# U as six products of rounded factors instead of two float32 products

## The edit

Each factor of U, the context rows `c_blk` and the transposed probabilities `p_t`, is rounded to float32r by ScalarE and its remainder taken by GpSimd. U is then hi x hi + lo x hi + hi x lo for both halves b of the keys: six rounds of four tiles. One of the four U banks instead of two goes through `u_whole` and GpSimd, three instead of two through VectorE. The stages of maximum, subtraction, normalization and projections move by one turn, U of half 1 moves to the next turn, and the PSUM banks are assigned anew. The staging tiles of the weights share memory with `p_sb` and `p_t`.

```diff
             def u_product(g, r):
-                wait(pe, pt_done[r], g, 1, 1)
+                wait(pe, p_lo_done[r], g, 1, 1)
...
-                for b in range(2):
+                factors = [(b, keys_part, probs_part) for b in range(2)
+                           for keys_part, probs_part in ((c_hi, p_hi), (c_lo, p_hi), (c_hi, p_lo))]
+                for n, (b, keys_part, probs_part) in enumerate(factors):
                     for c in range(CHUNKS):
                         rows = slice(BLK * c, BLK * (c + 1))
-                        last = nc.tensor.matmul(ps_r[0:DC, U_BANK[r][c], :], c_blk[g.parity][rows, r, b, :],
-                                                p_t[r][rows, b, :, :], start=(b == 0), stop=(b == 1))
-                        if b == 1:
+                        last = nc.tensor.matmul(ps_r[0:DC, U_BANK[r][c], :], keys_part[g.parity][rows, r, b, :],
+                                                probs_part[r][rows, b, :, :], start=(n == 0), stop=(n == 5))
+                        if n == 5:
                             last.then_inc(u_done[c], 1)
+            def blocks_high(g):          # ScalarE
...
+                nc.scalar.activation(c_hi[g.parity][:, :, :, :], c_blk[g.parity][:, :, :, :], ACT.Copy
+                                     ).then_inc(c_hi_done, 1)
+            def probs_high(g, r):        # ScalarE
+                wait(act, pt_done[r], g, 1, 1)
...
+                nc.scalar.activation(p_hi[r][:, :, :, :], p_t[r][:, :, :, :], ACT.Copy).then_inc(p_hi_done[r], 1)
+            def blocks_low(g):           # GpSimd
+                wait(pool, c_hi_done, g, 1, 1)
+                nc.gpsimd.tensor_tensor(c_lo[g.parity][:, :, :, :], c_blk[g.parity][:, :, :, :],
+                                        c_hi[g.parity][:, :, :, :].bitcast(F32), ALU.subtract).then_inc(c_lo_done, 1)
+            def probs_low(g, r):         # GpSimd
+                wait(pool, p_hi_done[r], g, 1, 1)
+                nc.gpsimd.tensor_tensor(p_lo[r][:, :, :, :], p_t[r][:, :, :, :], p_hi[r][:, :, :, :].bitcast(F32),
+                                        ALU.subtract).then_inc(p_lo_done[r], 1)
```

TensorE's list per turn:

```diff
-                at(n, 2, queries)
-                at(n, 7, quad, 3)
-                at(n, 3, project, 3)
-                at(n, 3, project, 2)
-                at(n, 3, project, 0)
-                at(n, 3, project, 1)
-                at(n, 3, project, 5)
-                at(n, 2, keys)
-                at(n, 7, rows_of)
-                at(n, 3, project, 7)
-                at(n, 4, scores, 1)
-                at(n, 5, u_product, 0)
-                at(n, 2, project, 6)
-                at(n, 6, quad, 0)
-                at(n, 2, project, 4)
-                at(n, 6, quad, 1)
-                at(n, 5, u_product, 1)
-                at(n, 3, scores, 0)
-                at(n, 6, quad, 2)
+                at(n, 7, quad, 2)
+                at(n, 6, u_product, 1)
+                at(n, 3, scores, 0)
+                at(n, 2, keys)
+                at(n, 7, quad, 3)
+                at(n, 2, project, 2)
+                at(n, 2, project, 3)
+                at(n, 2, project, 0)
+                at(n, 2, project, 1)
+                at(n, 2, project, 4)
+                at(n, 1, queries)
+                at(n, 2, project, 7)
+                at(n, 2, project, 6)
+                at(n, 7, rows_of)
+                at(n, 3, scores, 1)
+                at(n, 5, u_product, 0)
+                at(n, 6, quad, 0)
+                at(n, 6, quad, 1)
+                at(n, 2, project, 5)
```

GpSimd's list per turn:

```diff
+                at(n, 1, norm_root)
+                at(n, 6, u_low, 0)
+                at(n, 5, scale, 1)
+                at(n, 1, norm_scale)
+                at(n, 6, u_low, 1)
+                at(n, 5, probs_low, 0)
+                at(n, 4, scale, 0)
+                at(n, 1, queries_high)
+                at(n, 5, probs_low, 1)
+                at(n, 4, blocks_low)
+                at(n, 1, queries_low)
```

More of the change, by code:

```diff
@@ L38 @@
 LOOP = (DEPTH // 2, GROUPS // 2 - 1)
[L42 to L50, removed]
+PROJ = (2, 3, 0, 1, 4, 7, 6, 5)
+PROJ_BANK = (3, 2, 0, 1, 0, 0, 2, 1)
+U_BANK = ((1, 3, 2, 4), (1, 0, 3, 2))
+HIGH = (1, 2, 0, 3)
+LOW_DVE = (1, 2, 0)
+WHOLE = 3
+X_BANK, C_BANK, ROWS_BANK = 4, 4, 0
 class Turn:
@@ L122, in xattn_kernel @@
         u_sb = [sb(f"u_sb{i}", [P128, 2, HEADS, GTOK], F32R) for i in range(2)]
-        u_all = [sb(f"u_all{i}", [DC, BANK]) for i in range(2)]
+        u_all = sb("u_all", [DC, BANK])
         wq_hi = sb("wq_hi", [P128, HP, P128], F32R)
@@ L132, in xattn_kernel @@
         c_blk = [sb(f"c_blk{i}", [P128, GP, 2, DC]) for i in range(2)]
+        c_hi = [sb(f"c_hi{i}", [P128, GP, 2, DC], F32R) for i in range(2)]
+        c_lo = [sb(f"c_lo{i}", [P128, GP, 2, DC], F32R) for i in range(2)]
         ct_hi = [sb(f"ct_hi{i}", [DC, GTOK], F32R) for i in range(2)]
@@ L141, in xattn_kernel @@
         p_t = [sb(f"p_t{i}", [P128, 2, HEADS, BLK]) for i in range(2)]
+        p_hi = [sb(f"p_hi{i}", [P128, 2, HEADS, BLK], F32R) for i in range(2)]
+        p_lo = [sb(f"p_lo{i}", [P128, 2, HEADS, BLK], F32R) for i in range(2)]
         x_res = [sb(f"x_res{i}", [P128, 2, DQ]) for i in range(2)]
@@ L156, in xattn_kernel @@
         bet = sb("bet", [DQ, 1])
[L157 to L160, removed]
+        wq_sb, wk_sb, wv_sb = (p[:, :, :].rearrange("p h k -> p (h k)") for p in p_sb[0:3])
+        wk_sb, wv_sb = wk_sb[0:DC, :], wv_sb[0:DC, :]
+        wo_sb = p_t[0][:, :, :, :].rearrange("p b h q -> p (b h q)").rearrange("p (c d) -> p c d", d=DQ)
         wv_t = sb("wv_t", [P128, HP, DC])
@@ L184, in xattn_kernel @@
             for n in ("s_done", "max_done", "sub_done", "exp_done", "sum_done", "inv_done", "p_done", "pt_done"))
+        p_hi_done, p_lo_done = ([sem(f"{n}{r}") for r in range(GP)] for n in ("p_hi_done", "p_lo_done"))
         u_hi_done, u_all_done, u_lo_dve, u_lo_pool, u_moved = (
@@ L189, in xattn_kernel @@
         u_done = [sem(f"u_done{c}") for c in range(CHUNKS)]
-        late_done, late_out, soon_done, soon_out = (
-            sem(n) for n in ("late_done", "late_out", "soon_done", "soon_out"))
+        proj_done, proj_out = sem("proj_done"), sem("proj_out")
+        c_hi_done, c_lo_done = sem("c_hi_done"), sem("c_lo_done")
         xt_done, h_all_done, h_hi_done, h_lo_done = (
@@ L206, in proj_home @@
             return (q_sb, k_sb)[k // 4][g.parity][:, c:c + 2, :]
[L208 to L212, removed]
         def wait_proj_out(eng, k, g, ahead=0):
-            _, out_sem, per, place = proj_sems(k)
-            wait(eng, out_sem, g, per, per * ahead + place + 1)
+            wait(eng, proj_out, g, len(PROJ), len(PROJ) * ahead + PROJ.index(k) + 1)
         def u_chunk(u, g, r, c):
@@ L261, in move_thirds @@
             def move_thirds(g, r):
-                wait(sp, u_lo_dve[r], g, 2, 2)
-                wait(sp, u_lo_pool[r], g, 2, 2)
+                wait(sp, u_lo_dve[r], g, 3, 3)
+                wait(sp, u_lo_pool[r], g, 1, 1)
                 v = u_sb[g.parity][:, :, :, r * P128:(r + 1) * P128].bitcast(F32)
@@ L270, in next_blocks @@
             def next_blocks(g):
-                for c in range(CHUNKS):
-                    wait(sp, u_done[c], g, 2, -2)
+                wait(sp, c_lo_done, g, 1, -1)
                 load_blocks(g)
@@ L301, in turn @@
                 at(n, 6, move_thirds, 0)
-                if n.fixed is None or n.fixed >= 6:
-                    at(n, 4, next_blocks)
-                at(n, 6, move_thirds, 1)
+                if n.fixed is None or n.fixed >= 5:
+                    at(n, 3, next_blocks)
+                at(n, 6, load_residual)
                 if n.fixed is None or n.fixed >= 2:
                     at(n, 0, next_keys)
[L307 to L310, removed]
                 if n.fixed is None or n.fixed >= 1:
                     at(n, -1, next_x)
+                if n.fixed == 5:
+                    move_b()
+                at(n, 6, move_thirds, 1)
+                at(n, 7, store)
             run(sp, turn)
@@ L340, in queries_high @@
                 wait(pool, h_all_done, g, 1, 1)
-                wait(pool, late_done, g, len(LATE), -len(LATE) - 2)
+                wait(pool, proj_done, g, len(PROJ), -len(PROJ) - 4)
                 nc.gpsimd.tensor_tensor(h_hi[g.parity][:, :], h_all[g.parity][:, :], one[:, :].to_broadcast([DQ, GTOK]),
@@ L354, in scale, with u_low @@
                                         ALU.mult).then_inc(p_done[r], 1)
[L356 to L360, removed]
-            def turn(n):
[L363 to L368, removed]
+            def blocks_low(g):
[6 more added lines that the diff above has]
+                                        ALU.subtract).then_inc(p_lo_done[r], 1)
+            def u_low(g, r):
+                wait(pool, u_all_done[r], g, 1, 1)
+                wait(pool, u_hi_done[r], g, CHUNKS, HIGH.index(WHOLE) + 1)
+                nc.gpsimd.tensor_tensor(u_chunk(u_lo, g, r, WHOLE), u_all[:, :].rearrange("p (h q) -> p h q", q=BLK),
```

(183 more changed lines are left out.)

2 lines of the change are left out of this document (removed).

## What the kernel has to compute

```python
h = _layernorm(x, gamma, beta)
Q = (h @ Wq).reshape(B, NQ, N_HEADS, HEAD_DIM)
K = (context @ Wk).reshape(B, NC, N_HEADS, HEAD_DIM)
V = (context @ Wv).reshape(B, NC, N_HEADS, HEAD_DIM)
attn = jnp.einsum('bihd,bjhd->bhij', Q, K)
attn = jax.nn.softmax(attn, axis=-1) * scale
vals = jnp.einsum('bhij,bjhd->bihd', attn, V).reshape(B, NQ, INNER)
out = vals @ Wo + bo
return x + out
```

## Baseline

| | |
|---|---|
| time, median of 3 | 608.04 us |
| time of the profiled execution | 606.61 us |
| its span | 604.8 us |
| TensorE matmul busy | 568.8 us (94%) |
| VectorE busy | 458.5 us (76%) |
| ScalarE busy | 441.9 us (73%) |
| GpSimd busy | 398.1 us (66%) |
| chain that ended last | 90% TensorE; 21% of the span in the U matmuls (L704) |
| exponential, ScalarE L414, 128x1024 | 64 times, mean 1054 ns |
| cast of U, ScalarE L402, 96x512 | 256 times, mean 599 ns |

### Profiler output for the unedited kernel

One profiled execution on the slowest core, in us unless ns is written; L12 is line 12 of the kernel. 1 busy time (PEld: TensorE's weight loads), 2 busy tenths in 40 slices (PEclk: granted clock), 3 DMA queues, 4 the chain that ended last, 5 costly groups with the idle time before them and its releaser, 6 DMA issues.

```text
span 604.8 us, 21590 instructions
## 1 busy us (share of the span) xinstructions
PE 568.8 (94%) x8056; PEld 469.5 (78%) x8056; DVE 458.5 (76%) x682; ACT 441.9 (73%) x813; POOL 398.1 (66%) x360
## 2 busy tenths in 40 slices
PE   5997999999999999999999999999999999999675
PEld 4985777887887778788777887887778878877444
DVE  2379887878888778788877787888778788868830
ACT  3677777777877777778777777877777778777540
POOL 4257776668767766786676667766766687655650
PEclk8899999999999999999999999999999999999987
DMA  7112333443323334433333344323324432233322
GB/s 178 40 44 53 89 93 73 101 99 89 74 71 90 83 81 98 98 81 71 80 90 75 92 98 98 74 68 87 89 73 98 99 73 67 70 79 77 92 69 53
DMA packets 110259, 49.94 MB, mean 83 GB/s; under 512 B 34384, under 2 KB 109904, under 8 KB 110224
## 3 DMA queue, kind: packets, MB, share of 16 engines
q1 hardware_dynamic: 109648, 48.93, 33.9%
q10 hardware_dynamic: 576, 0.53, 0.3%
HBM read 19.66 MB, written 4.19 MB: 39 GB/s over the span
## 4 chain that ended last, share of the span: by engine, by line
PE 90%; issue 3%; DVE 3%; ACT 2%; DMA 1%; SPq 0%; DVEq 0%; ACTq 0%
PE ps_r L704 21%; PE ps_r L595 11%; PE ps_s L674 11%; PE ps_r L596 10%; PE ps_r L597 10%; PE ps_o L595 9%; PE ps_o L596 7%; PE ps_o L597 7%; PE ps_r L606 1%; PE ps_r L729 1%; ACT u_sb L402 1%; PE ps_r L616 1%; DMA wk_sb<-in_L_xattn_Wk 1%; PE ps_o L754 1%; DVE rowmax L505 0%
## 5 line engine op out<-in xcount | busy, mean ns | idle before, releaser
L359 POOL TENSOR_TENSOR u_sb<-u_all,u_sb 96x512 fp32r<-96x512 f32 x128 | 164.2, 1284 | 136.1 <-ACT u_sb L402 136.0
L402 ACT ACTIVATE u_sb<-ps_r 96x512 fp32r<-96x512 f32 x256 | 143.0, 599 | 56.6 <-PE ps_r L704 56.6
L704 PE MATMUL ps_r<-p_t,c_blk 32*96 32x512 f32 x1024 | 126.2, 606 | 8.0 <-issue 5.6
L352 POOL TENSOR_TENSOR p_sb<-p_sb,rowinv 128x1024 f32<-128x1024 f32 x64 | 121.6, 1900 | 9.1 <-DVE rowinv L520 7.0
L595 PE MATMUL ps_o<-u_sb,b_hi 128*128 128x256 f32 x384 | 116.4, 303 | 9.8 <-issue 9.8
L596 PE MATMUL ps_o<-u_sb,b_hi 128*128 128x256 f32 x384 | 110.3, 287 | 0.0
L597 PE MATMUL ps_o<-u_sb,b_lo 128*128 128x256 f32 x384 | 110.0, 287 | 0.0
L505 DVE TENSOR_REDUCE rowmax<-ps_s 128x16 f32<-128x1024 f32 x64 | 77.8, 1216 | 27.8 <-PE ps_s L674 27.8
L533 DVE TENSOR_TENSOR u_sb<-ps_r,u_sb 96x512 fp32r<-96x512 f32 x128 | 82.3, 679 | 19.9 <-ACT u_sb L402 19.9
L408 ACT ACTIVATE u_all<-ps_r 96x512 f32<-96x512 f32 x128 | 76.7, 599 | 24.5 <-PE ps_r L704 24.5
L515 DVE TENSOR_REDUCE rowsum<-p_sb 128x16 f32<-128x1024 f32 x64 | 77.4, 1210 | 16.6 <-ACT p_sb L414 16.6
(11 more groups left out here) (55 smaller groups left out, 1072.5 us busy)
## 6 DMA issues: line engine op xcount, KB each, us to landing
u_sb<-u_sb SPq DMA_DIRECT2D x192, 128.0 KB, 2.4
c_blk<-in_ctx SPq DMA_DIRECT2D x256, 24.0 KB, 1.8
x_in<-in_x SPq DMA_DIRECT2D x32, 128.0 KB, 2.3
x_res<-in_x SPq DMA_DIRECT2D x32, 128.0 KB, 2.4
out_x<-x_res SPq DMA_DIRECT2D x32, 128.0 KB, 2.0
c_t<-in_ctx SPq DMA_DIRECT2D x32, 96.0 KB, 2.3
wq_sb<-in_L_xattn_Wq ACTq DMA_DIRECT2D x1, 512.0 KB, 4.2
wo_sb<-in_L_xattn_Wo SPq DMA_DIRECT2D x1, 512.0 KB, 9.0
```

The lines of the kernel that those rows point to most:

```text
L352: nc.gpsimd.tensor_tensor(probs(g, r)[:, :, :], probs(g, r)[:, :, :], rowinv[r][:, :].unsqueeze(2).to_broadcast([P128, HEADS, NK]), ALU.mu ...
L359: nc.gpsimd.tensor_tensor(u_chunk(u_lo, g, r, c), u_all[c - 2][:, :].rearrange("p (h q) -> p h q", q=BLK), u_chunk(u_hi, g, r, c).bitcast( ...
L402: nc.scalar.activation(u_chunk(u_hi, g, r, c), u_bank(r, c), ACT.Copy).then_inc(u_hi_done[r], 1)
L704: last = nc.tensor.matmul(ps_r[0:DC, U_BANK[r][c], :], c_blk[g.parity][rows, r, b, :], p_t[r][rows, b, :, :], start=(b == 0), stop=(b == 1))
```

## Forecast, written ahead of the run

TensorE was taken to bound the kernel: a 605 us span, less 29 us from shorter U products, plus some 10 us for VectorE's pauses, gives 586 us, 587 for the time. The range was 574 to 605 us.

## Timing with the edit

Run time went up by 16.6%.

The changed kernel takes 708.57 us (median of four runs, 703.54 to 712.54) against 607.79 us before (median of four): ratio 1.166, 95% interval 1.159 to 1.174. It is 101 us slower.

The account below looks back on a forecast made before the run.

Parts of the forecast that it names:

- TensorE bounds the turn, at 17.43 us: Steady loop before the change: TensorE busy 197.03 of 200 us at full clock; one turn between two transposes takes 17.43 us.
- if the others keep up: Condition on the steady turn falling from 17.43 to 16.5 us, worth 29 us over 32 groups: other engines must keep pace.
- A U product falls from 1.97 to about 1.5 us: TensorE's U product: six rounded rounds of 0.24 us, 1.44 in all, about 1.5 with a first load; saves about 0.45 us twice a turn.
- VectorE gets 15.6 us of work a turn: VectorE in the steady loop: 14.2 us a turn plus two U remainders at 0.68 us makes 15.6 of 16.5 us.
- 0.2 to 0.4 us are given back for its pauses: Pauses between VectorE's instructions: 0.2 to 0.4 us a turn lost again, some 10 us in all.
- as forecast (up to 15.6, and 14.9): Work a turn after the change: GpSimd rises from 12.3 to 14.5 to 15.6 us, ScalarE from 13.6 to 14.9 us.
- Filling and draining stay at 47 us: Outside the steady loop: 32 groups make 558 us, filling and draining about 47 us, with no change to it in the sum.
- The strongest way to a slower kernel: Transposed probabilities reach TensorE late over ScalarE and GpSimd, VectorE and GpSimd slowing each other: 17.9 us turn, 622 us; slower overall 0.12.

## Afterwards

### Why the prediction was wrong

Predicted were 587 us, with 574 to 605 as the range; measured were 708.57 us.

The main cause is the place of one transfer. The first matmul of a group's product with B waits until every fourth head of U has been moved to partitions 96 to 127. The move for the second half of the group stood behind eleven other transfers in SyncE's list (behind eight in the kernel before), and was issued 3.2 us after its data were there. TensorE then stood still for 2.33 us a turn, 71.8 us in all (9.8 us in the kernel before), and behind the pause ran for about 3.4 us at half its clock. With this move issued directly behind the same move of the first half, and nothing else changed, the kernel took 625.98 us instead of 708.57: 82.6 of 101 us.

- **TensorE bounds the turn, at 17.43 us, and the gain follows "if the others keep up".** Right for the kernel before. The failing step was the condition: it was tested by the busy time of three compute engines only. The sum had no term for the transfer that the product with B waits for, nor for the clock behind such a wait. The order of a list, not the load of an engine, made the time: 2.33 us of pause and about 1.7 us by the half clock (half of 3.4) a turn. Added to the 16.42 us of a turn with nothing late they make 20.45 us; 20.27 were measured.
- **A U product falls from 1.97 to about 1.5 us, twice a turn, which saves 0.9 us.** Mis-sized, though the mechanism is right: 1.60 us on the chain of the changed kernel, and 0.66 us saved a turn by the two products once nothing is late. The whole turn was then 16.42 us, where 16.5 had been forecast, and (17.43 - 16.42) x 32 = 32 us where 29 had been. That the turn fits so well is in part luck: a third of the 1.0 us comes from the pauses around the products, which the sum did not have.
- **VectorE gets 15.6 us of work a turn, and 0.2 to 0.4 us are given back for its pauses.** The work was sized fairly: with the addition of epsilon moved to ScalarE, VectorE was busy 176.29/200 x 16.42 = 14.5 us, and 15.6 us less that addition, which took 0.8 us in the kernel before, is 14.8. GpSimd with 15.5 us and ScalarE with 14.6 us in the changed kernel are as forecast (up to 15.6, and 14.9). What was missed is the hold: a two-element addition takes 3.0 us, because it waits for GpSimd, which now has a subtraction of 2.4 us directly ahead of its scaling. With the transfer early this makes VectorE the limit at 17.45 us a turn, and eats the whole gain in the loop; taking the addition off VectorE then gave 23.1 us (625.98 to 602.89). It is the second cause, hidden behind the first: without the early transfer the same edit gave nothing (712.67 us).
- **Filling and draining stay at 47 us.** Wrong too. The transposes of the output are the last matmuls of each group. Here they are for the kernel before, the changed one, the changed one with the move early, and that one with the addition on ScalarE as well (durations min/median/max in ns, first and last start in us):

```profile
L729 PE MATMUL ps_r<-ident,o_t x64: 272/272/328, 77.4 to 601.7; 128*128 128x128 f32 x64
```

```profile
L763 PE MATMUL ps_r<-ident,o_t x64: 270/273/476, 99.9 to 701.5; 128*128 128x128 f32 x64
```

```profile
L763 PE MATMUL ps_r<-ident,o_t x64: 270/273/473, 98.0 to 622.5; 128*128 128x128 f32 x64
```

```profile
L767 PE MATMUL ps_r<-ident,o_t x64: 270/273/476, 99.1 to 598.0; 128*128 128x128 f32 x64
```

  The first output comes 21 to 23 us later in all three forms of the changed kernel. From the first to the last output the four need 524.3, 601.6, 524.5 and 498.9 us. So the best variant gains 25.4 us there and loses 21.7 us ahead of it, which is why it is only 0.7% faster than the kernel before. Part of the loss is the clock: between 40 and 80 us the changed kernel ran at 0.82 with 35.01 us of work, the kernel before at 1.00 with 36.02. Which part of the new stages costs the filling its 21 to 23 us was not tried, and stays open.
- **The strongest way to a slower kernel** had been named as probabilities that reach TensorE late, with VectorE and GpSimd slowing each other: 622 us at a turn of 17.9 us. The mutual slowing is real, but the waits of the U products for the probabilities' remainder came to 3.9 us in all in the changed kernel. That the kernel with the early transfer took 625.98 us, close to those 622, is luck: its turn was 17.45 us, and the rest lies in the filling. The cause of the large loss was not among the rivals.

The loss adds up from these four lines. The profiled executions differ by 704.6 - 604.8 = 99.8 us: 22.5 us ahead of the first output (99.9 - 77.4) and 77.3 us from there to the last (601.6 - 524.3). The early transfer takes the 77.3 us down to 0.2 us and leaves 20.6 of the 22.5 us.

### What to carry to other kernels

When a change lays out anew the lists of all engines, go through the list of the engine that only issues transfers as well: for each transfer that somebody waits for, ask what stands ahead of it and how long that takes to issue (here 5.7 us for eleven). Ask also how much room there was before: here the same transfer landed 2.8 us ahead of its use, and the change used up that slack and more. An idle gap of TensorE can cost almost twice its length by the clock: here a gap of 2.33 us and about 3.4 us at the half clock behind it were a loss of nearly 4. And a fix can look worthless because another wait hides it: the same edit gave nothing alone, and 23 us once the first wait was gone.

### What the runs showed of the hardware

- A VectorE addition of 128x2 elements took 3.0 us beside GpSimd, as a tensor_scalar and as a tensor_tensor with both inputs in SBUF alike, across the boundary of two GpSimd instructions in a row (2.39 and 1.90 us); it ended within 0.02 us of the second. The shortest of its executions took 0.16 us.
- With the pause of 2.33 us in each turn, TensorE's clock fell to half for about 3.4 us a turn. Adding 2.35 us of useless matmuls in place of the pause shortened the kernel by 26 us (708.57 to 682.68, one run), since the clock then stayed at 1.00.
- Four row tiles with 512 columns of the rounded type take 1.6 us for six rounds (0.27 us a round), where float32 took 0.49 us a round; six rounded rounds are cheaper than the four of float32.
